# Wq and Wk in column parts, fewer dummy products and a new order of calls in a four-stage graph kernel

### What does this kernel compute?

```python
x = _layernorm(x + _L0_gnn_ref(x, adj, ...))   # 12-head attention, masked by adj
x = _layernorm(x + _L1_gnn_ref(x, adj, ...))   # two directed graph convolutions
x = _layernorm(x + _L2_gnn_ref(x, ...))        # 12-head attention with an output product
x = _layernorm(x + _L3_gnn_ref(x, adj, ...))   # two directed graph convolutions, unbiased norm
```

```python
q = _split_heads(input_graph @ Wq + bq)
k = _split_heads(input_graph @ Wk + bk)
v = _split_heads(input_graph @ Wv + bv)
scores = jnp.einsum('bhqd,bhkd->bhqk', q, k) / jnp.sqrt(HD) + beta * adj_e
scores = jnp.where(adj_e > 0, scores, -9e15)
out = jnp.einsum('bhqk,bhkd->bhqd', softmax(scores), v)
```

### What was edited?

Wq and Wk come in six loads, each of 128 columns (`first_columns`), and each is split as it lands. A product of q or k of the first layer waits for its own column part. The dummies are 5, 0 and 4. The counts of the semaphores follow, since the list of whole matrices now begins with Wv. The lists of calls of all engines are put in a new order throughout; their beginnings are shown.

```diff
-                sp.wait_ge(core.first_low_split, CH)
+            if m < 5:
+                sp.wait_ge(core.first_low_split, CH * (m - 2))
...
+def first_columns(tile, n):
+    return tile[:, n // CH, :, (n % CH) * P:(n % CH + 1) * P]
...
-    def load_first(c):
-        sp.dma_start(core.raw[:, 0, c, :], mats[0][c * P:(c + 1) * P, :]).then_inc(core.first_loaded[c], 16)
+    def load_first(n):
+        cols = mats[n // CH].rearrange("(c p) n -> p c n", p=P)[:, :, (n % CH) * P:(n % CH + 1) * P]
+        sp.dma_start(first_columns(core.raw, n), cols).then_inc(core.first_loaded[n], 16)
...
     load_first(0)
     load_first(1)
     load_first(2)
-    load_matrix(1)
     load_adj(0, 0, 2)
+    load_first(3)
+    load_first(5)
+    load_first(4)
     load_matrix(2)
     load_x(2, 2, 4)
+    load_v_bias(1)
+    load_matrix(4)
+    load_adjT(1)
     load_v_bias(0)
+    load_adj(1, 2, 8)
     load_x(3, 4, 8)
-    load_adj(1, 2, 8)
+    load_matrix(3)
...
-WARM_UPS = 12, 2, 10
+WARM_UPS = 5, 0, 4
...
     def project(k, m, matrix, bank, done, ready):
-        if matrix > 0:
+        if matrix > 1:
             weights.need(matrix)
+        else:
+            pe.wait_ge(core.first_low_split, CH * matrix + m + 1)
...
     project_q(0, 0)
     project_q(0, 1)
     turn_small_rows()
+    project_k(0, 0)
     project_q(0, 2)
-    project_k(0, 0)
     project_k(0, 1)
     project_k(0, 2)
+    head_scores(0, 0)
+    transpose_x(1, 0)
     project_v(0, 0)
-    head_scores(0, 0)
     project_v(0, 1)
-    transpose_x(1, 0)
     transpose_x(1, 1)
     head_scores(0, 1)
     project_k(1, 0)
+    project_k(1, 1)
...
     load_small_rows()
     x_high(0, 0)
+    x_high(0, 1)
     split_first_high(0)
-    x_high(0, 1)
     split_first_high(1)
     split_first_high(2)
-    split_high(1)
-    split_high(2)
+    split_first_high(3)
+    split_first_high(4)
+    split_first_high(5)
     q_out(0, 0)
     q_out(0, 1)
     q_out(0, 2)
+    split_high(2)
     exponentials(0, 0, 0)
```

More of the change, by code:

```diff
@@ L212, in __init__ @@
         self.adjT_loaded = both("adjT_loaded")
-        self.first_loaded = [sem(f"first_loaded_{c}") for c in range(CH)]
+        self.first_loaded = [sem(f"first_loaded_{m}_{c}") for m in range(2) for c in range(CH)]
         self.raw_loaded = [sem(f"raw_loaded_{i}") for i in range(RAW + 1)]
@@ L557, in project @@
         at = (m % 2) * 2 * P
-        first = matrix == 0 and m == 0
         mm = split_matmul(pe, ps[:, bank, at:at + 2 * P], [
-            (wh[:, c, cols], wl[:, c, cols], core.xT_high[:, c, :], core.xT_low[:, c, :]) for c in range(CH)],
-            (lambda c: pe.wait_ge(core.first_low_split, c + 1)) if first else None)
+            (wh[:, c, cols], wl[:, c, cols], core.xT_high[:, c, :], core.xT_low[:, c, :]) for c in range(CH)])
         if m != 0:
@@ L922, in tensor_program @@
     linear(2, 0, 1, 2)
+    heads_product(3, 1)
     transpose_delta(2, 0, 1)
-    heads_product(3, 1)
     similarity(1, 1, 0)
     turn_heads(3, 1)
+    transpose_h(1, 1, 1)
+    linear(1, 1, 0, 0)
+    context(2, 0, 1)
+    linear(1, 1, 0, 1)
     transpose_delta(3, 0, 0)
[L928 to L931, removed]
+    linear(1, 1, 0, 2)
+    transpose_h(2, 1, 0)
+    transpose_h(3, 0, 1)
+    similarity(1, 1, 1)
     linear(3, 0, 0, 0)
+    transpose_x(4, 0)
+    similarity(3, 0, 1)
     linear(3, 0, 0, 1)
[L934 to L938, removed]
     linear(3, 0, 0, 2)
     linear(3, 0, 1, 0)
-    transpose_h(2, 1, 0)
+    context(3, 0, 0)
     transpose_delta(1, 1, 0)
-    context(3, 0, 0)
+    transpose_delta(3, 0, 1)
+    linear(3, 0, 1, 1)
     linear(1, 1, 1, 0)
-    linear(3, 0, 1, 1)
+    transpose_delta(1, 1, 1)
     context(1, 1, 0)
-    transpose_delta(3, 0, 1)
+    transpose_x(4, 1)
     linear(3, 0, 1, 2)
@@ L977, in tensor_program @@
     linear(3, 1, 0, 0)
-    project_v(4, 1)
[L979 to L985, removed]
+    transpose_h(3, 1, 1)
+    context(2, 1, 1)
+    linear(3, 1, 0, 1)
+    linear(3, 1, 0, 2)
+    transpose_delta(3, 1, 0)
+    similarity(3, 1, 1)
+    project_v(4, 1)
     linear(3, 1, 1, 0)
@@ L988, in tensor_program @@
     linear(3, 1, 1, 1)
+    transpose_x(5, 0)
+    transpose_x(5, 1)
+    transpose_probs(4, 0, 0)
     linear(3, 1, 1, 2)
-    transpose_x(5, 1)
     transpose_delta(3, 1, 1)
+    transpose_probs(4, 0, 1)
+    project_k(5, 0)
     head_scores(4, 1)
-    project_k(5, 0)
     project_k(5, 1)
@@ L1456, in scalar_program @@
     exponential(0, 1, 1)
+    h_out(2, 0, 1)
+    relu(1, 0)
     h_out(3, 0, 0)
-    relu(1, 0)
+    exponentials(3, 1, 0)
+    probs_out(3, 1, 0)
+    exponential(2, 0, 1)
     h_out(1, 1, 0)
-    exponentials(3, 1, 0)
-    exponential(2, 0, 1)
-    probs_out(3, 1, 0)
     exponentials(3, 1, 1)
     exponentials(3, 1, 2)
+    probs_out(3, 1, 1)
+    probs_out(3, 1, 2)
     exponential(3, 0, 0)
     relu(1, 1)
-    probs_out(3, 1, 1)
-    probs_out(3, 1, 2)
     heads_copy(3, 1)
+    relu(2, 0)
+    h_out(1, 1, 1)
     normalise(7)
+    exponential(1, 1, 0)
+    h_out(3, 0, 1)
     normalise(8)
-    h_out(1, 1, 1)
-    h_out(3, 0, 1)
-    exponential(1, 1, 0)
+    h_out(2, 1, 0)
+    exponential(1, 1, 1)
     x_high(4, 0)
     exponential(3, 0, 1)
-    relu(2, 0)
-    exponential(1, 1, 1)
     split_high(9)
-    h_out(2, 1, 0)
+    normalise(9)
     split_high(10)
-    normalise(9)
+    relu(2, 1)
     x_high(4, 1)
-    relu(2, 1)
+    h_out(2, 1, 1)
+    split_high(11)
     exponential(2, 1, 0)
-    h_out(2, 1, 1)
-    relu(3, 0)
     q_out(4, 0)
     q_out(4, 1)
+    relu(3, 0)
     h_out(3, 1, 0)
-    split_high(11)
     exponential(2, 1, 1)
     q_out(4, 2)
+    relu(3, 1)
     exponential(3, 1, 0)
-    normalise(10)
-    relu(3, 1)
     exponentials(4, 0, 0)
@@ L1500, in scalar_program @@
     h_out(3, 1, 1)
+    normalise(10)
+    split_high(12)
+    exponential(3, 1, 1)
+    normalise(11)
+    normalise(12)
     x_high(5, 0)
-    normalise(11)
-    exponential(3, 1, 1)
-    split_high(12)
     x_high(5, 1)
+    probs_out(4, 0, 0)
+    probs_out(4, 0, 1)
     exponentials(4, 1, 0)
     exponentials(4, 1, 1)
+    exponentials(4, 1, 2)
+    probs_out(4, 0, 2)
     q_out(5, 0)
     q_out(5, 1)
-    normalise(12)
-    exponentials(4, 1, 2)
     q_out(5, 2)
-    probs_out(4, 0, 0)
-    probs_out(4, 0, 1)
-    probs_out(4, 0, 2)
+    normalise(13)
     out_high(4, 0)
+    normalise(14)
     split_high(13)
-    normalise(13)
-    normalise(14)
-    exponentials(5, 0, 0)
+    split_high(14)
     probs_out(4, 1, 0)
@@ L1629, in scalar_program @@
     m_high(6, 0, 2)
+    normalise(22)
+    linear_copy3(4, 1, 0)
+    relu(5, 0)
+    linear_copy3(4, 1, 1)
+    exponential3(4, 1, 0)
+    relu(5, 1)
     exponential3(4, 1, 1)
-    relu(5, 1)
-    normalise(23)
-    linear_copy3(4, 1, 0)
-    linear_copy3(4, 1, 1)
     h_high3(5, 1, 0)
@@ L2080, in vector_program @@
     score_max(1, 0, 1)
+    maxima(0, 0, 0)
+    exp_bias(0, 0, 0)
     score_max(1, 0, 2)
-    maxima(0, 0, 0)
     score_max(1, 0, 3)
-    y_stats(1)
     score_max(1, 1, 0)
     score_max(1, 1, 1)
+    score_max(1, 1, 2)
+    add_residual(1)
+    score_max(1, 1, 3)
     k_out(2, 0)
+    heads_inverse(1, 0)
+    k_out(2, 1)
+    y_stats(1)
     y_aggregate(1)
-    exp_bias(0, 0, 0)
-    heads_inverse(1, 0)
-    score_max(1, 1, 2)
-    k_out(2, 1)
     k_out(2, 2)
     split_low(3)
-    score_max(1, 1, 3)
+    v_out(2, 0)
     split_low(4)
@@ L2158, in vector_program @@
     score_max(3, 0, 2)
-    y_stats(4)
+    score_max(3, 0, 3)
+    centre(0, 0, 1)
     masked_delta(1, 0, 0)
-    score_max(3, 0, 3)
+    denominator(1, 0, 0)
     split_low(7)
-    centre(0, 0, 1)
-    linear_out(1, 0, 1, 0)
-    denominator(1, 0, 0)
-    join(1, 0, 0)
-    v_out(3, 1)
-    y_aggregate(4)
-    heads_inverse(3, 0)
+    y_aggregate(4)
+    v_out(3, 1)
+    join(1, 0, 0)
+    heads_inverse(2, 1)
+    z_stats(1, 0, 0)
+    linear_out(1, 0, 1, 0)
     linear_out(1, 0, 1, 1)
+    z_variance(1, 0, 0)
@@ L2171, in vector_program @@
+    linear_out(0, 1, 0, 0)
     split_low(8)
-    linear_out(0, 1, 0, 0)
+    linear_out(0, 1, 0, 1)
     deltas(1, 0, 1)
-    linear_out(0, 1, 0, 1)
-    linear_out(1, 0, 1, 2)
-    z_stats(1, 0, 0)
-    z_variance(1, 0, 0)
+    centre(1, 0, 0)
     maxima(2, 0, 0)
-    heads_inverse(2, 1)
+    masked_delta(1, 0, 1)
     exp_bias(2, 0, 0)
     heads(2, 1)
+    linear_out(1, 0, 1, 2)
+    maxima(0, 1, 0)
     add_residual(5)
+    exp_bias(0, 1, 0)
+    denominator(1, 0, 1)
+    heads_inverse(3, 0)
@@ L2215, in vector_program @@
-    z_variance(0, 1, 0)
+    z_stats(0, 1, 0)
+    denominator(2, 0, 0)
     score_max(3, 1, 0)
     score_max(3, 1, 1)
+    score_max(3, 1, 2)
+    score_max(3, 1, 3)
+    z_variance(0, 1, 0)
+    centre(1, 0, 1)
+    join(2, 0, 0)
     maxima(2, 0, 1)
-    score_max(3, 1, 2)
-    join(2, 0, 0)
     exp_bias(2, 0, 1)
     z_stats(2, 0, 0)
+    deltas(2, 0, 1)
     z_variance(2, 0, 0)
-    score_max(3, 1, 3)
-    centre(0, 1, 0)
     linear_out(0, 1, 1, 2)
     masked_delta(0, 1, 1)
-    deltas(2, 0, 1)
```

(316 more changed lines are left out.)

784 lines of the change are left out of this document (367 added, 417 removed).

### Where does the old version spend its time?

The page is one execution under the profiler, slowest core; times in us unless marked ns, Lnnn a source line. Parts: engine busy times, 40 slices in busy tenths (PEclk is TensorE's granted clock), DMA queues, the critical chain, the costliest instruction groups (busy, mean ns, idle before and its releaser), DMA issues. The chain is left out here.

```text
span 402.9 us, 9421 instructions; the slowest of 8 cores (401.6 to 402.9 us)
## 1 busy us (share of the span) xinstructions
PE 386.7 (96%) x3207; PEld 357.7 (89%) x3207; DVE 290.8 (72%) x1070; ACT 232.2 (58%) x721; POOL 199.2 (49%) x303
## 2 busy tenths in 40 slices
PE   8999999999999999999999999999999999999980
PEld 8889999898989898999988899988999999999860
DVE  2474868569678778887898979968664656467686
ACT  3388986776525534143557898667863363454452
POOL 2203231633256664745468671452862553575785
PEclk9999999999999999999999999999999999999995
DMA  7995053003300001202008104022000000000012
GB/s 196 218 159 150 2 158 86 2 1 86 94 2 2 2 0 39 80 2 60 1 2 114 48 18 108 14 61 59 2 2 2 13 2 0 15 2 20 2 59 80
DMA packets 14805, 19.74 MB, mean 49 GB/s; under 512 B 932, under 2 KB 14758, under 8 KB 14758
## 3 DMA queue, kind: packets, MB, share of 16 engines
q1 hardware_dynamic: 14752, 19.14, 19.3%
q10 hardware_dynamic: 6, 0.00, 0.0%
HBM read 17.57 MB, written 1.57 MB: 48 GB/s over the span
## 5 line engine op out<-in xcount | busy, mean ns | idle before, releaser
L1231 ACT ACTIVATE probs<-scores,neg_max 128x128 f32<-128x128 f32 x192 | 74.4, 393 | 11.5 <-DVE neg_max L1770 11.1
L103 PE MATMUL psum<-high,hT_low 128*128 128x384 f32 x192 | 69.6, 362 | 0.0
L104 PE MATMUL psum<-low,hT_high 128*128 128x384 f32 x192 | 64.6, 337 | 0.0
L105 PE MATMUL psum<-high,hT_high 128*128 128x384 f32 x192 | 64.6, 336 | 0.0
L1770 DVE CUSTOM_DVE_ANT_0 scores<-psum,edge_bias 128x128 f32<-128x128 f32 x192 | 43.0, 285 | 7.2 <-issue 4.4
L103 PE MATMUL psum<-xT_high,low 128*128 128x256 f32 x144 | 42.1, 293 | 0.4 <-DVE xT_low L1734 0.4
L103 PE MATMUL psum<-hT_high,low 128*128 128x256 f32 x144 | 41.8, 290 | 0.6 <-DVE hT_low L1944 0.6
L2779 POOL TENSOR_TENSOR z<-z,gain 128x384 f32<-128x384 f32 x28 | 28.6, 1023 | 26.4 <-DVE z L1938 17.0
L1262 ACT ACTIVATE x<-y,y_shift,y_rstd 128x384 f32<-128x384 f32 x30 | 21.0, 704 | 34.7 <-POOL y_shift L2752 34.4
L104 PE MATMUL psum<-hT_low,high 128*128 128x256 f32 x144 | 40.6, 282 | 0.0
L105 PE MATMUL psum<-hT_high,high 128*128 128x256 f32 x144 | 40.6, 282 | 0.0
(11 more groups left out here) (156 smaller groups left out, 1115.8 us busy)
## 6 DMA issues: line engine op xcount, KB each, us to landing
out_dram<-x SPq DMA_DIRECT2D x8, 192.0 KB, 2.0
raw<-in_L_gnn_WlT_dram SPq DMA_DIRECT2D x2, 576.0 KB, 9.1
raw<-in_L_gnn_WsT_dram SPq DMA_DIRECT2D x2, 576.0 KB, 7.4
raw<-in_L_gnn_WrT_dram SPq DMA_DIRECT2D x2, 576.0 KB, 4.8
raw<-in_L_gnn_W_leftT_dram SPq DMA_DIRECT2D x2, 576.0 KB, 5.5
raw<-in_L_gnn_W_rightT_dram SPq DMA_DIRECT2D x2, 576.0 KB, 4.8
raw<-in_L_gnn_W_linT_dram SPq DMA_DIRECT2D x2, 576.0 KB, 5.0
x<-in_x_dram SPq DMA_DIRECT2D x1, 768.0 KB, 14.4
```

What stands on the lines that cost most here:

```text
L103: pe.matmul(out, sl, mh, start=(i == 0), stop=False)
L104: pe.matmul(out, sh, ml, start=False, stop=False)
L105: last = pe.matmul(out, sh, mh, start=False, stop=(i == n - 1))
L1231: ins = act.activation(core.probs[:, g, pos, :], core.scores[:, g, pos, :], ACT.Exp, scale=-1.0, bias=core.neg_max[:, g, pos:pos + 1], acc ...
```

### What were the times without the change?

| | before |
|---|---|
| median of three runs | 404.77 us (404.61 to 405.41) |
| the profiled execution | 404.67 us, span of its slowest core 402.9 us |
| TensorE busy (matmul) | 386.7 us, 96% |
| VectorE, ScalarE, GpSimd busy | 290.8, 232.2, 199.2 us |
| granted clock of TensorE, mean of each core | 0.989 to 0.992 |
| TensorE's longest waits in the first 100 us | 1.1 (zeros for the dummies), 0.5, 0.5, 0.4 us |
| DMA, mean over the span | 49 GB/s; 196 GB/s in the first fortieth, 218 in the second |

### What did the forecast say?

The prediction took TensorE to bound the kernel, at 96% of the span. The second pair's 2.2 us gain, with middle and tail neutral, gave 404.8 - 2.2 = 402.6 us, range 401.2 to 404.3.

### What happened to the run time?

Slower: a run takes 2.2% more time than it did.

The change made the kernel slower: 413.83 us in the median of 4 runs (412.59 to 415.23), against 404.77 us (404.61 to 405.41). The ratio is 1.0215, 95% interval 1.0193 to 1.0238.

What follows compares the result with a forecast made beforehand.

Steps and rivals of the forecast that it cites:

- The first product near 7 us: Start: with five dummies before x's transposes and one column part of Wq needed, TensorE's first product starts near 7, not 9.30 us.
- Wk's last near 14: Start: with Wk coming in parts, Wq's and Wk's six parts are multiplied by about 14 us in place of 16.9.
- Wv's at 17: Start: the same bytes lie ahead of Wv, so its product starts at about 17 us, against 17.40 before.
- the second pair's first at 22.2: Second pair's first product: about 2.2 us earlier, at 22.2 us against 24.39, as other work fills part of the hole.
- Work that starts earlier arrives at the end nearly whole: Whole kernel: TensorE idles only about 4 us after 30 us, so an earlier start should reach the end nearly whole.
- The new orders are neutral in the middle and in the tail: Middle, and tail of 11 us behind the last product: new call orders expected neutral, give or take 1 us.
- Smaller packets may take 0.3 us: Start: smaller packets may take 0.3 us of the second pair's gain of about 2.2 us.
- the same bytes lie ahead of Wv: Start: Wv's transfer has the same bytes ahead of it, so its product was let start at about 17 us.
- The strongest way to the other side: TensorE's clock falls for some 6 us, half-speed products give back 3 us, time 405.6 us; slower given chance 0.10.
- the hole ahead of Wv: TensorE's gap before Wv's product, partly filled by first-graph head scores (0.95 us) and second-pair transposes; might make the clock fall.
- what the forecast feared: Start: thinner dummies or the gap before Wv's product make TensorE's clock fall for some 6 us, giving back 3 us.

### Why was the prediction wrong?

I forecast 402.6 us; it took 413.83 us. **The main cause is the new order of calls, in two parts of about equal size.** Behind 60 us it costs every core about the same: put alone into the kernel before, it took 410.27 us against 405.45 (+1.07%), and from the third pair's first head scores to the end a core needs 348.8 us in place of 344.3. Between 20 and 60 us some cores lose up to 4.6 us on balance, to late transfers that the new lists put ahead of TensorE's work and to a stop whose cause is open: with the changes up to that call alone, loads included, the kernel took 409.57 us (+0.88%), and six of its cores stood above 406 us while one ended at 402.1. With the loads, the dummies and the start of before and only the calls behind 25 us in the new order, it took 412.2 to 415.6 us (+1.99%).

Point by point:

- *The first product near 7 us, Wk's last near 14, Wv's at 17, the second pair's first at 22.2.* On the slowest core, before anything disturbed it, three of the four are right to within half a microsecond: 7.38, 16.88 and 22.57 us. Wk's last product starts at 14.76 us there and at up to 15.7 on the others, 0.8 to 1.7 us late, and four of the eight cores missed 22.2 by more than a microsecond, as they waited for the bias row told of below.
- *Work that starts earlier arrives at the end nearly whole.* Right for a core, wrong for the time. With the start alone changed, six of eight cores ended at 400.7 to 401.2 us, about 1.5 us ahead of before, but the time was the same (ratio 0.9992, 0.9967 to 1.0016), since the slowest of eight counts: in the profiled execution one core stood still for 1.81 us, and in each of the five the slowest core's span was 1.9 to 3.0 us longer than the fastest one's. The forecast rests on the trace of one core.
- *The new orders are neutral in the middle and in the tail, give or take 1 us.* This is the step that failed. They cost 4.5 us behind 60 us. TensorE's waits there came to 2.4 us before, so new lists could win little there and lose much. It is lost in small waits (0.79 us for VectorE at 91 us, 0.45 and 0.73 for ScalarE's relu, 0.62 for its norm, 0.66 for GpSimd's scaled probabilities, 0.75 for VectorE's masked scores at 389 us), 3.2 us more in sum than before. The other 1.3 us show as busy time of the same 2671 products (332.2 us against 330.6), and which calls it belongs to stays open, as does which engine's new order makes the waits. The tail behind the last product was neutral: 10.8 us before, 10.7 after on core 2.
- *Smaller packets may take 0.3 us; the same bytes lie ahead of Wv.* Right for Wv; what smaller packets cost, no run shows by itself. But I counted only the transfers that the start waits for and looked at no order between a list's calls and later transfers. The changed VectorE list has the first v with its bias row ahead of the low part of the second pair's x, and the load list issues that row at 14.0 us in place of 5.7: VectorE waited up to 4.5 us for it, and TensorE 4.04 us on one core. With the changes up to the third pair's head scores alone, TensorE waited 1.2 to 5.0 us for that low part on all eight cores. The changed ScalarE list splits the next layer's first two weights ahead of a copy that TensorE needs; with the load order of before that wait took 4.66 us. Exchanging the loads only moved the wait: with the bias row early the kernel took 412.3 to 415.9 us, with all loads in the old order 413.6 to 415.4. With the order of calls of before from 25 us on, the same start took 404.4 to 405.5 us.
- *The strongest way to the other side: the clock falls, and 3 us are given back.* The price was about right: after 3.26 us of idle time core 0 ran at 0.50 from 32 to 38 us, which cost about 3 us again. In the profiled execution of the changed kernel the clock stood at 1.00 on all cores through the dummies and the hole ahead of Wv, and fell later, in or behind stalls of TensorE that the forecast didn't have. But what the forecast feared does occur: in the traces of kernels with the new start the clock fell to 0.50 between 7 and 13 us on 3 of 40 cores and stayed there for up to 7 us (on one through 12 to 18 us, whose first product of the second pair then started at 26.7 us in place of 22.3 to 23.7); with the old start it fell there on none of 24. Behind 20 us the length of a stall alone doesn't tell whether the clock falls: it did with 2.38, 2.41, 2.57, 2.93 and 3.18 us and with every longer one, and it didn't with 1.81, 2.67, 2.82, 2.90 and 2.95 us. The Trainium skill, "TensorE: Matmul & The Clock Gate", section "HAM oscillation — how this bites in real kernels", tells of a wait for a DMA that is long enough to let the clock fall, so that the products behind it start slow. The traces here agree in that, with 0.50 behind waits of 3.93 and 4.04 us that a late transfer made.

What stays open: the stop of 3.26, 2.57 and 1.81 us in the middle of one group of products, where the profile names "issue" and no semaphore. Reads of instructions by DMA lie near it, as the last section tells, but no run took them away. Also open is how the losses of the executions that weren't profiled divide among the places.

### What carries over to other kernels?

In fixed lists, judge a new order by what each call waits for: a call that hangs on a late transfer must not stand ahead of one that the bottleneck engine needs, on any engine, and the load list is only half of that. Where the bottleneck waits 2.4 us in 344, a reordering can hardly win and can easily lose, so change the orders apart from the feature and time both halves. On several cores read all of them: the slowest counts, so slack for late transfers is worth more than a microsecond won on the best core.

### What did the runs show of the hardware?

TensorE can stand still between two like products that wait for nothing in the program. It did so in the same group of products (heads x v of the first graph), after 6 of 24, on core 0 (3.26 us) and core 5 (0.55 us) after, and for 2.57 us on a core of the kernel with the bias row early; with the start alone changed, after 2 of 24 for 1.81 us. In the queue view of core 0 after, 29.4 to 31.6 us, within that stop, there stand:

```profile
q1 hardware_dynamic: 251, 0.35, 90.5%
q8 instruction: 1, 0.02, 2.7%
...
```

In 20 to 29.4 us core 0 has no packet of queue 8, while the same view of core 3 before has one. That a late read of instructions behind data packets stops the engine fits this, but isn't shown, and two things speak against a simple form of it: the packet also counts in 29.0 to 29.6 us, while the stop lasts until 31.98, and in the stop of 1.81 us (28.6 to 30.4 us, with the start alone changed) there is no such packet, only one in the half microsecond ahead of it. The Trainium skill, "Runtime: NRT & Kernel Launch", section "Instruction fetch mechanics", says that each sequencer fetches its instructions in blocks of 16 KiB through a DMA queue of its own, mostly hidden. The trace has such reads (one packet of 0.02 MB on queue 8), and whether they were hidden here no run shows.

The landing of one transfer varies more between the cores than all that the start could win: the same bias row of 192 KB, issued at 13.94 us on core 2 and at 14.04 us on core 6 of one execution, let VectorE's call start at 20.44 and at 24.73 us.
